# Moving work of a state-space scan layer from VectorE and GpSimd to ScalarE, with the output product in smaller pieces

## What was changed

Three pieces of work move. The diagonal blocks of B, but for the first set, are built by ScalarE in eight operations of 128x64 for each block, where GpSimd made one of 128x512. The direct term of the second direction is scaled by ScalarE into a buffer of SBUF and added to the sum by GpSimd, where VectorE did both in one operation. The output product of a batch element is made in 16 pieces of 128x128, each with all eight steps of the contraction in one accumulation, copied out by ScalarE alone; they are made in slots 1 to 14 of the next batch element, two at a time in slots 11 and 14, and GpSimd finishes row blocks in slots 5, 9, 12 and 15.

The core of the diff, indented eight columns less:

```diff
     where = lambda slot: (slot // 16, slot // 8 % 2, slot % 8)
+    pieces_at = {at: [at - 1] for at in range(1, 11)}
+    pieces_at.update({11: [10, 11], 12: [12], 13: [13], 14: [14, 15]})
+    gated_at = {5: 0, 9: 1, 12: 2, 15: 3}
+    def copies(slot):
+        return max(slot // 16 - 1, 0) * len(pieces_at) + (sum(at <= slot % 16 for at in pieces_at) if slot >= 16 else 0)
...
-        def build(r, c):
+        def build_first(c):
             if c == 0:
-                pool.wait_ge(b_loaded[r % 2], (r // 2 + 1) * 32)
-            if r >= 2 and c == 0:
-                pool.wait_ge(dbu_full, 4 * 64 * (r - 1))
-            pool.tensor_tensor(diag[r % 2][:, c, :, :, :],
-                               b_tm[r % 2][:, :, 2 * c:2 * c + 2].unsqueeze(2).broadcast_to([P, 4, 64, 2]),
+                pool.wait_ge(b_loaded[0], 32)
+            pool.tensor_tensor(diag[0][:, c, :, :, :],
+                               b_tm[0][:, :, 2 * c:2 * c + 2].unsqueeze(2).broadcast_to([P, 4, 64, 2]),
                                half[:, :].unsqueeze(1).unsqueeze(3).broadcast_to([P, 4, 64, 2]), ALU.mult
-                               ).then_inc(diag_ready, 1)
+                               ).then_inc(diag_first, 1)
+        def add_direct(slot):
+            b, s, m = where(slot)
+            y = y_sum[b % 2][:, m, :]
+            pool.wait_ge(z_direct, slot + 1)
+            pool.wait_ge(y_added, slot - 7)
+            pool.tensor_tensor(y, y, z_scaled[:, :], ALU.add).then_inc(direct_added, 1)
...
         def output(b, t):
-            pool.wait_ge(o_drained, 2 * (b * TT + t + 1))
+            pool.wait_ge(o_drained, b * len(pieces_at) + (4, 8, 11, 14)[t])
             if t == 0:
...
                                c_rows[(r * 4 + q) % ROWS][:, :, :], ALU.mult).then_inc(weighted, 1)
-            if q == 3 and r + 1 < 2 * B:
-                build(r + 1, m)
+            if q == 3 and slot + 1 < SLOTS and where(slot + 1)[1] == 1:
+                add_direct(slot + 1)
             if q == 2 and slot >= 1 and where(slot - 1)[1] == 1:
                 gating(slot - 1)
-            if q == 1 and b >= 1 and slot % 16 in (5, 9, 13):
-                output(b - 1, slot % 16 // 4 - 1)
-            if q == 1 and b >= 2 and slot % 16 == 1:
-                output(b - 2, TT - 1)
-        output(B - 2, TT - 1)
+            if q == 0 and b >= 1 and slot % 16 in gated_at:
+                output(b - 1, gated_at[slot % 16])
         gating(SLOTS - 1)
...
             b, s, m = where(slot)
-            if s == 0:
-                act.wait_ge(du_ready, slot + 1)
+            act.wait_ge(du_ready, slot + 1)
+            if s == 1:
+                done = b * 8 + m
+                if done:
+                    act.wait_ge(direct_added, done)
+                act.activation(z_scaled[:, :], z_bank, ACT.Copy, scale=cols[:, DPC + 8 + m:DPC + 8 + m + 1]
+                               ).then_inc(z_direct, 1)
+            else:
                 if b >= 2:
-                    act.wait_ge(o_full, (b - 2) * 4 * TT + (4 * TT - 1 if m < 4 else 4 * TT))
+                    act.wait_ge(o_full, (b - 1) * 4 * TT)
                 act.activation(y_sum[b % 2][:, m, :], z_bank, ACT.Identity, scale=cols[:, DPC + m:DPC + m + 1],
...
+        def build(r, c):
+            if c == 0:
+                act.wait_ge(b_loaded[r % 2], (r // 2 + 1) * 32)
+            if r >= 2 and c == 0:
+                act.wait_ge(dbu_full, 4 * 64 * (r - 1))
+            for k in range(4):
+                for n in range(2):
+                    ins = act.activation(diag[r % 2][:, c, k, :, n], half[:, :], ACT.Copy,
+                                         scale=b_tm[r % 2][:, k, 2 * c + n:2 * c + n + 1])
+            ins.then_inc(diag_ready, 1)
...
-        def half_output(piece):
-            act.wait_ge(o_full, 2 * piece + 1)
-            if piece >= 1:
-                act.wait_ge(o_drained, piece)
-            act.activation(o_part[:, :], z_bank[:, 0:256], ACT.Copy).then_inc(o_halved, 1)
+        def output_copy(b, pieces):
+            act.wait_ge(o_full, b * 4 * TT + pieces[-1] + 1)
+            if b * TT + pieces[0] // 4 >= 1:
+                act.wait_ge(out_ready, b * TT + pieces[0] // 4)
+            to = slice(pieces[0] % 4 * P, (pieces[-1] % 4 + 1) * P)
+            act.activation(o_gated[:, to], z_bank[:, 0:len(pieces) * P], ACT.Copy).then_inc(o_drained, 1)
...
                     turned_du(slot + 1)
-                if c == 5 and b >= 1 and slot % 2 == 0:
-                    half_output((b - 1) * 2 * TT + slot % 16 // 2)
+                if c == 5 and b >= 1 and slot % 16 in pieces_at:
+                    output_copy(b - 1, pieces_at[slot % 16])
+                if c == 3 and slot // 8 + 1 < 2 * B:
+                    build(slot // 8 + 1, m)
                 if c == 7 and slot + 2 < SLOTS:
...
                     pe.wait_ge(du_ready, slot)
-                part = slot - 18
-                if part >= 0 and part % 2 == 0:
-                    pe.wait_ge(o_halved, part // 2 + 1)
-                if part >= 0 and part % 2 == 1:
-                    pe.wait_ge(o_drained, part // 2 + 1)
+                if copies(slot - 2):
+                    pe.wait_ge(o_drained, copies(slot - 2))
             for k in ks:
...
             if slot % 8 == 0:
-                pe.wait_ge(diag_ready, r * 8 + c + 1)
+                pe.wait_ge(*((diag_ready, (r - 1) * 8 + c + 1) if r >= 1 else (diag_first, c + 1)))
             if chunk >= 2:
...
-        def output(b, piece, ks):
-            t, h = piece // 2, piece % 2
-            if b == 0 and piece == 0 and ks[0] == 0:
+        def output(b, piece, to):
+            t, h = piece // 4, piece % 4
+            if b == 0 and piece == 0:
                 pe.wait_ge(w_out_loaded, 16)
-            pe.wait_ge(gated_ready, b * ET + ks[-1] + 1)
-            for k in ks:
-                last = pe.matmul(z_bank[:, 0:256], y_sum[b % 2][:, k, t * P:(t + 1) * P],
-                                 w_out[:, k, h * 256:(h + 1) * 256], start=(k == ks[0]), stop=(k == ks[-1]))
+            pe.wait_ge(gated_ready, (b + 1) * ET)
+            for k in range(ET):
+                last = pe.matmul(z_bank[:, to * P:(to + 1) * P], y_sum[b % 2][:, k, t * P:(t + 1) * P],
+                                 w_out[:, k, h * P:(h + 1) * P], start=(k == 0), stop=(k == ET - 1))
             last.then_inc(o_full, 1)
...
                 turn(slot + 1)
-            if c == 4 and b >= 1:
+            if c == 4 and b >= 1 and slot % 16 in pieces_at:
                 pe.wait_ge(z_direct, min(slot + 2, SLOTS))
-                output(b - 1, slot % 16 // 2, range(slot % 2 * 4, slot % 2 * 4 + 4))
+                for to, piece in enumerate(pieces_at[slot % 16]):
+                    output(b - 1, piece, to)
             if c == 5 and slot + 2 < SLOTS:
...
                                      ALU.add, ALU.mult).then_inc(du_ready, 1)
-            if s == 1:
-                y = y_sum[b % 2][:, m, :]
-                dve.wait_ge(y_added, slot - 7)
-                dve.scalar_tensor_tensor(y, z_bank, cols[:, DPC + i:DPC + i + 1], y,
-                                         ALU.mult, ALU.add).then_inc(z_direct, 1)
...
             dve.wait_ge(summed, 16 * (slot + 1))
-            dve.wait_ge(z_direct, slot + 1)
+            if s == 1:
+                dve.wait_ge(direct_added, b * 8 + m + 1)
+            else:
+                dve.wait_ge(z_direct, slot + 1)
             dve.tensor_tensor(y, acc[0], y, ALU.add).then_inc(acc_drained, 1)
...
-        def output(b, piece):
-            t, h = piece // 2, slice(piece % 2 * 256, (piece % 2 + 1) * 256)
-            at = b * 2 * TT + piece
-            dve.wait_ge(o_full, 2 * (at + 1))
-            dve.wait_ge(o_halved, at + 1)
-            if b * TT + t >= 1:
-                dve.wait_ge(out_ready, b * TT + t)
-            dve.tensor_tensor(o_gated[:, h], z_bank[:, 0:256], o_part[:, :], ALU.add).then_inc(o_drained, 1)
...
                 scaled_input(slot + 1)
-            if c == 6 and b >= 1 and slot % 2 == 1:
-                output(b - 1, slot % 16 // 2)
         add_sums(SLOTS - 1)
```

More of the change, by code:

```diff
@@ L2108, in scan_layer @@
         delta_x = sb("delta_x", [P, T])
-        o_part = sb("o_part", [P, 256])
         mx = [sb(f"mx{i}", [P, T]) for i in two]
@@ L2112, in scan_layer @@
         o_gated = sb("o_gated", [P, D])
+        z_scaled = sb("z_scaled", [P, T])
         gate = sb("gate", [P, D])
@@ L2132, in scan_layer @@
         acc_drained, y_added, gated_ready = sem("acc_drained"), sem("y_added"), sem("gated_ready")
-        o_full, o_halved, o_drained = sem("o_full"), sem("o_halved"), sem("o_drained")
+        o_full, o_drained = sem("o_full"), sem("o_drained")
+        diag_first, direct_added = sem("diag_first"), sem("direct_added")
         o_scaled, out_ready = sem("o_scaled"), sem("out_ready")
@@ L2194, in _ @@
                             sp.wait_ge(dl_full, 16 * r)
-                            sp.wait_ge(diag_ready, 8 * r)
```

(8 more changed lines are left out.)

## The computation

```python
def _ssm(u, Wdbc, Wdt, bdt, Alog, Dp):               # u: batch, 512 steps, 1024 channels
    dlt, Bm, Cm = split(u @ Wdbc.T, [64, 80])         # Bm, Cm: 16 states for each step
    delta = softplus(dlt @ Wdt.T + bdt)
    dA  = exp(delta[..., None] * -exp(Alog))
    dBu = delta[..., None] * Bm[:, :, None, :] * u[..., None]
    h = dA_t * h + dBu_t                              # over the 512 steps
    y = sum_n(h * C_t)                                # over the 16 states
    return y + u * Dp                                 # u * Dp: the direct term
...
z1 = mz @ Wc1.T + bc1;  y1 = silu(mx) * _ssm(z1, ...)
z2 = flip(mz @ Wc2.T + bc2);  y2 = silu(mx) * flip(_ssm(z2, ...))
out = (y1 + y2) @ Wf.T + bf + skip
return x + gate * out
```

## Where the time went without the edit

| | value |
|---|---|
| median of three runs | 5372.08 us (5368.58 to 5372.79) |
| the profiled execution's own time | 5372.22 us |
| its span in the trace | 5370.4 us |
| busy share of the span: PE, DVE, ACT, POOL | 97%, 79%, 55%, 54% |
| chain of waits, share of the span: POOL, PE, DVE, ACT | 23%, 22%, 3%, 0% |
| scan, DVE L2607: mean of one, busy sum of 2048 | 1200 ns, 2336.2 us |
| multiplication by C, POOL L2282: mean of one, busy sum of 512 | 4567 ns, 2331.2 us |
| copy of a half output piece, ACT L2346, 128x256 from PSUM: mean | 381 ns |
| direct term in the first direction, ACT L2324, 128x512 from PSUM: mean | 777 ns |
| gating operand and sum of an output row block, POOL L2266 and L2269: mean | 1288 and 1279 ns |

### Its profile

How to read it: one execution, slowest core, us unless ns; L and a number is a source line. 1 busy time by engine, 2 the same in 40 slices (tenths; PEclk the granted TensorE clock), 3 DMA queues, 4 the chain that set the end, 5 groups by cost and what they waited for, 6 DMA issues and landing times.

```text
span 5370.4 us, 134609 instructions
## 1 busy us (share of the span) xinstructions
PE 5188.2 (97%) x56814; PEld 3089.2 (58%) x56814; DVE 4238.0 (79%) x6022; ACT 2928.1 (55%) x4944; POOL 2897.5 (54%) x948
## 2 busy tenths in 40 slices
PE   8899989998999999789999999999999999999999
PEld 3555545554455555444455666666666666666665
DVE  1466646664577777745499999999999999999997
ACT  0122222222466666612477777777777677776774
POOL 0011101110000000034499999999999999999997
PEclk9999999999999999989999999999999999999999
DMA  7222222222455554556411112111121111211111
GB/s 248 96 73 67 65 77 59 68 67 79 156 167 183 192 179 168 169 175 209 146 53 34 53 63 71 59 40 55 65 71 51 47 55 65 69 43 50 63 61 37
DMA packets 328126, 503.46 MB, mean 94 GB/s; under 512 B 47577, under 2 KB 189786, under 8 KB 317290
## 3 DMA queue, kind: packets, MB, share of 16 engines
q1 hardware_dynamic: 324642, 489.73, 27.8%
q10 hardware_dynamic: 2896, 5.34, 0.3%
HBM read 314.16 MB, written 142.00 MB: 85 GB/s over the span
## 4 chain that ended last, share of the span: by engine, by line
POOL 23%; PE 22%; DVE 3%; issue 3%; ACT 0%; POOLq 0%; DVEq 0%; ACTq 0%
POOL sc_state L2282 20%; PE wide L2450 8%; PE wide L2466 7%; PE wide L2423 5%; DVE sc_state L2607 3%; PE wide L2478 1%; POOL sc_diag L2249 1%; POOL sc_y_sum L2259 1%; PE wide L2430 1%; PE wide L2405 0%; POOL sc_resid L2269 0%; POOL sc_o_gated L2266 0%; PE wide L2486 0%; DVE sc_y_sum L2585 0%; ACT sc_decay L2384 0%
## 5 line engine op out<-in xcount | busy, mean ns | idle before, releaser
L2282 POOL TENSOR_TENSOR sc_state<-sc_state,sc_c_rows 128x2048 f32<-128x2048 f32 x512 | 2331.2, 4567 | 125.6 <-DVE sc_state L2607 124.4
L2607 DVE TENSOR_TENSOR_SCAN sc_state<-sc_decay,wide 128x512 f32<-128x512 f32 x2048 | 2336.2, 1200 | 31.3 <-PE wide L2450 24.2
L2450 PEld LDWEIGHTS wide<-sc_diag,sc_du_t 64*64 64x64 f32 x32768 | 1047.9, 133 | 525.9 <-issue 346.0
L2450 PE MATMUL wide<-sc_diag,sc_du_t 64*64 64x128 f32 x32768 | 1218.8, 272 | 18.4 <-DVE sc_state L2607 17.9
L2466 PE MATMUL wide<-sc_state,half 64*64 64x512 f32 x8192 | 1198.1, 591 | 2.5 <-POOL sc_state L2282 2.1
L2384 ACT ACTIVATE sc_decay<-sc_delta,neg_a 128x512 f32<-128x512 f32 x1024 | 723.6, 718 | 452.4 <-DVE sc_state L2607 447.4
L2384 ACT ACTIVATE sc_decay<-sc_delta_x,neg_a 128x512 f32<-128x512 f32 x1024 | 710.1, 717 | 286.8 <-DVE sc_state L2607 282.6
L2466 PEld LDWEIGHTS wide<-sc_state,half 64*64 64x64 f32 x8192 | 405.7, 133 | 162.9 <-issue 128.3
L2423 PE MATMUL wide<-set 128*128 128x512 f32 x1024 | 476.1, 608 | 0.0
L751 POOL TENSOR_SCALAR l_rstd<-l_mv 128x4 f32<-128x4 f32 x16 | 3.8, 234 | 564.6 <-DVE l_mv L948 564.6
L2423 PEld LDWEIGHTS wide<-set 128*128 128x128 f32 x1024 | 185.1, 191 | 208.7 <-issue 208.7
(11 more groups left out here) (258 smaller groups left out, 7490.7 us busy)
## 6 DMA issues: line engine op xcount, KB each, us to landing
l_prob_bt<-p_d SPq DMA_DIRECT2D x512, 128.0 KB
sc_c_rows<-c_d SPq DMA_DIRECT2D x64, 1024.0 KB, 4.7
p_d<-ahead_xs SPq DMA_DIRECT2D x112, 512.0 KB, 2.6
set<-wz_tiles SPq DMA_DIRECT2D x128, 256.0 KB, 2.7
x<-ahead_out SPq DMA_DIRECT2D x24, 1024.0 KB, 5.0
l_k_tm<-l_k_blocks SPq DMA_DIRECT2D x256, 64.0 KB, 2.0
ahead_x_wk<-x SPq DMA_DIRECT2D x16, 1024.0 KB, 7.4
sc_mx<-mx_d SPq DMA_DIRECT2D x64, 256.0 KB, 2.8
```

Source lines behind the costliest of these rows:

```text
L2282: pool.tensor_tensor(state[quad % STATES][:, :, :], state[quad % STATES][:, :, :], c_rows[(r * 4 + q) % ROWS][:, :, :], ALU.mult).then_inc ...
L2450: last = pe.matmul(to[cols_to, k, :, :], du_t[slot % 2][rows, k, of * 64:(of + 1) * 64], diag[r % 2][rows, c, k, :, :], start=True, stop=True)
L2607: dve.tensor_tensor_scan(state[quad % STATES][:, step % 4, order], decay[step % DECAYS][:, order], pair[:, i, order], 0.0, ALU.mult, ALU.a ...
```

## Timing with the edit

Change in run time: +1.3%.

The changed kernel takes 5443.72 us (5440.06 to 5445.94, four runs) against 5371.9 us before: 1.0133 times as long, interval 1.0118 to 1.0149, 72 us slower. The profiled execution's span is 5441.0 us.

A forecast was written before the change was run, and what follows sets the result against it. It took GpSimd to bound the second direction; 2.5 to 3.5 us saved in each of seven batch elements and 5.9 in the first, about 27 us less a few for TensorE, gave 5348 us, range 5312 to 5392.

The forecast's parts named there:

- VectorE's loss of 70 us: In the scan, VectorE loses 64 direct terms and 56 additions, 70 us, paying only as far as GpSimd and TensorE follow.
- 5.9 was forecast: Batch element 0, which has no output product: the change was to save 5.9 us there.
- GpSimd is filled to 168.4 us in the second direction: Second direction: GpSimd rises from 165.3 to about 168.4 of 169 us and becomes the limit; VectorE's 7 us buy 1 to 2.
- the first direction gives 1.6 us: First direction: GpSimd falls below 155 us, and VectorE's four fewer additions give 1.6 us.
- TensorE's pieces: Output product: a new piece's sixteen loads take 1.9 to 2.2 us, up to 9 us more per batch element, mostly in gaps.
- ScalarE has 45 us free per eight slots: ScalarE in the scan: eight copies a slot, at most 0.38 us each, fill 24 us, the rest under 10; not the limit.
- The strongest way to slower: Scan: three GpSimd stalls of 2.6 us, two doubled pieces of 1.9 us more, 11.6 against 6.5 saved; near 5400 us; slower 0.25.

## Afterwards

### Why the prediction was wrong

The change makes the kernel 72 us slower, and the main cause is a load that ScalarE now waits for in order: 56 us. The scan goes in slots, eight of 128 channels for each direction of a batch element. ScalarE builds the first block of the next B early in the first slot of each direction, where GpSimd had built it at that slot's end. SyncE issues the load of that B only then, behind loads that wait for GpSimd. ScalarE stood 61.0 us in all before its blocks, and decays and the copy that TensorE waits for stood behind them. With the loads of B and of the step-size inputs issued earlier in the changed kernel the time fell from 5443.72 to 5387.87 us and ScalarE's waits before its blocks to nothing. By the traces of these two kernels some 39 us of this were TensorE's own wait, and some 15 us the slower work behind it, at a granted clock of 0.50 for 3.4 or 6.8 us in nine of fifteen first slots.

- *VectorE's loss of 70 us pays only as far as GpSimd and TensorE can follow.* Right, and it paid still less than forecast. From batch element 1 on an ordinary slot took 21.13 us after and 21.14 before. In batch element 0, which has no output product, slots of the second direction fell from 20.95 to 20.72 us where no load was waited for, some 1.5 us in all, where 5.9 was forecast. The Trainium skill's page "Perfetto Trace Analysis", section "Identifying the Most-Contended Engine", advises optimizing the engine with the highest occupancy first, and warns against reading TensorE by its matmul busy time; by that VectorE, busy 168.5 of 169 us, was the one. The runs here disagree: taking the direct term off VectorE and the blocks off GpSimd was worth 4.2 us together, as the changed kernel with its loads issued earlier took 5387.87 us and the kernel before with the new output product alone 5392.07.
- *GpSimd is filled to 168.4 us in the second direction and takes over as its limit; the first direction gives 1.6 us.* The size was right (168.5 us measured in batch element 4), the engine wrong. TensorE issued without a wait from one product for z to the next, through 21.16 us of a slot before and 21.11 after, and never waited for GpSimd before its sums. The first direction, with the loads moved up, gave 0.5 us (168.95 to 168.4). With half of the output product left out as well, ordinary slots fell to 20.72 us, and only then did GpSimd show, with waits of 1.5 us in two places of a batch element.
- *TensorE's pieces, up to 9 us more per batch element, mostly in gaps.* The load price was about right, the gaps weren't there. A piece's sixteen loads took 1.88 us against the forecast 1.9 to 2.2. But in slots 11 and 14, which make two pieces, the slot grew by 1.6 and 1.7 us over before, and the slots without a piece, at 20.8 and 20.9 us, gave back 0.3 at most. The new output product alone made the kernel before 19.6 us slower, where the forecast allowed a few.
- *ScalarE has 45 us free per eight slots, so it isn't the limit.* This step failed most: it put ScalarE's cost at nothing, and it cost 55.9 us. Its work was sized well: eight copies in 2.0 us a slot against a bound of 3.0, and 137 us busy of 174 in the second direction. But free time in sum says nothing of a wait in the middle of its program. The Trainium skill's page "PSUM — Partial Sum Buffer", section "Engine vs sequencer instructions", calls ScalarE's queue strict FIFO. The trace agrees: in a first slot the decays and the copy that TensorE waited for started only after the block, which had stood 6.05 us.
- *The strongest way to slower, three GpSimd stalls of 2.6 us and two doubled pieces of 1.9 us, near 5400 us.* Half of it came: the doubled pieces did, the stalls didn't. Without the load's wait the change ends at 5387.87 us; the wait that took it to 5443.72 was not among the forecast's ways to slower.

By these runs 55.9 us for the load and 19.6 for the output product, less 4.2 for the moves, make 71.3 us of the 71.8 measured; that sum closes by construction, since the 4.2 is the difference of two of the runs. The traces give it a check of its own: 54.8 us more in the first slots, and with the output product alone 2.5 us more in each of seven batch elements, 18 us.

### What to carry to other kernels

When work moves to an engine with free time, read where in that engine's program it lands and when each of its inputs arrives: an early place in a queue that runs in order turns a load that was late but harmless into a wait of everything behind it. Such a wait can cost more than its length: here TensorE worked at half clock behind it, which added some 15 us to 39. And before relieving an engine that looks full, follow the order of TensorE's groups through one period: if it starts each behind the last, the period is TensorE's, and packing two pieces of its work into one slot costs nearly the whole second piece (1.6 to 1.7 us here, of 1.8).

### What the runs showed of the hardware

The same small B load landed 4.0 to 6.2 us after its issue when it was issued behind C loads of 1024 KB, and in 2.2 to 3.8 us when it was issued ahead of them (the scan's first pair, which didn't move, left out). In nine first slots of the changed kernel TensorE stood 1.9 to 5.3 us; during that or up to 1.4 us behind it its granted clock fell to 0.50 for 3.4 or 6.8 us, and its work up to the next z product took 1.1 to 2.2 us longer than at full clock. Eight ScalarE copies of 128x64 take 2.0 us together although one is timed at 0.343 us, so neighbours overlap.
